# A graph network on one core: node MLP and last layer norm placed among the sums over runs of the second layer

### What does this kernel compute?

```python
N, E, D = 12500, 212500, 64          # nodes, edges, features
x = layernorm(x + L0(x, src, dst, edge_attr))
x = layernorm(x + L1(x, src, dst, edge_weight))
# L1:
msg = x[src] * edge_weight[:, None]
agg = segment_sum(msg, dst)
h = relu((agg + x) @ W1 + b1)
return h @ W2 + b2                   # the node MLP
```

### What does the change do?

It does five things.

1. The node MLP, the residual, the layer norm and the store to `out` of a group are issued in `run_sums`. A helper `in_step(now, stages)` issues a part of group `g` when the loop stands at `c = last block of g + lag`. Lags on PE: 3 transposes, 4 product with `W1`, 5 product with `W2`. Lags on DVE: 7 residual, 8 mean, 9 subtract the mean, 11 sum of squares, 12 reciprocal and scale. On POOL the bias `b2` is added to `x1` with lag 0. After step 97 the loops go on, for 5 steps on PE and 12 on DVE, with these parts alone.
2. The MLP has its own PSUM tiles (`ps_rank`, `ps_cnt`, `ps_agg0`) and keeps the squares in `rest`. ACT runs its parts group by group, and SP the 13 stores.
3. A gather waits for the product that read its buffer, and is issued ahead of the wait for the reduction.
4. `node_mlp` remains for the other value of the flag. With these inputs it is one more stage that is jumped over.
5. `center`, `sum_squares`, `root`, `scale`, `square` and `in_turn` are defined earlier in the file, and two of them take a tile for the squares.

```diff
...
+        def sum_squares(e, at, squares=None):
+            return e.tensor_reduce(stat[0][:, at], tmp[:, at, :] if squares is None else squares, AX.X, ALU.add)
...
+        def square(e, at, squares=None):
+            return e.activation(tmp[:, at, :] if squares is None else squares, agg[:, at, :], ACT.Square)
...
         def run_sums():
             own = stage_sems(1)
+            d_, b_, tr, ev, h1, re, f2, f1, cen, sq, var, rt, nrm, o_ = (own(f"u_{k}") for k in (
+                "d", "b", "tr", "ev", "h1", "re", "f2", "f1", "cen", "sq", "var", "rt", "nrm", "o"))
+            G = -(-NB // T)
+            real = [slice(g * T, min((g + 1) * T, NB)) for g in range(G)]
+            pairs = [-(-(r.stop - r.start) // 2) for r in real]
+            squares = [rest[:, 0:(r.stop - r.start) * D].rearrange("p (b d) -> p b d", d=D) for r in real]
+            ps_in, ps_mid, ps_out = ps_rank, ps_cnt, ps_agg[0]
+            def in_step(now, stages):
+                for lag, stage in stages:
+                    for g in range(G):
+                        if real[g].stop - 1 + lag == now:
+                            stage(g)
             R = 5
             size = RUN * SW // 2
             at = P * RUN + RUN
...
             pl, oh, mm, red, ad = (own(f"t_{k}") for k in ("pl", "oh", "mm", "red", "ad"))
             gate = only_if(near_i, True)
             with nc.Block() as block:
-                block.sync(lambda e: clear_stage(e, 0))
+                @block.sync
+                @cleared(0)
+                @gate
+                def _(e):
+                    r = out.rearrange("(b p) d -> p b d", p=P)
+                    for g in range(G):
+                        e.wait_ge(nrm, g + 1)
+                        e.dma_start(r[:, real[g], :], agg[:, real[g], :]).then_inc(o_, 16)
+                    e.wait_ge(o_, 16 * G)
+                @block.scalar
+                @gate
+                def _(e):
+                    def node_rows(g):
+                        e.wait_ge(h1, g)
+                        e.wait_ge(tr, g + 1)
+                        e.activation(in_t[:, 0:pairs[g] * P], ps_in[:, 0:pairs[g] * P], ACT.Copy).then_inc(ev, 1)
+                    def hidden(g):
+                        e.wait_ge(f2, g)
+                        e.wait_ge(h1, g + 1)
+                        e.activation(hid_t[:, 0:pairs[g] * P], ps_mid[:, 0:pairs[g] * P], ACT.Relu, bias=wts["b1"][:, 0:1]).then_inc(re, 1)
+                    def square_(g):
+                        e.wait_ge(var, g)
+                        e.wait_ge(cen, g + 1)
+                        square(e, real[g], squares[g]).then_inc(sq, 1)
+                    def root_(g):
+                        e.wait_ge(var, g + 1)
+                        root(e, real[g]).then_inc(rt, 1)
+                    for g in range(G):
+                        node_rows(g)
+                        hidden(g)
+                        if g < G - 2:
+                            square_(g)
+                            root_(g)
+                    for g in range(max(G - 2, 0), G):
+                        square_(g)
+                        root_(g)
                 @block.gpsimd
                 @gate
                 def _(e):
+                    def biased(g):
+                        e.wait_ge(ad, real[g].stop)
+                        e.tensor_tensor(x1[:, real[g], :], x1[:, real[g], :],
+                                        wts["b2"][:, None, :].broadcast_to([P, real[g].stop - real[g].start, D]), ALU.add).then_inc(b_, 1)
                     def gather(c):
                         if c >= R:
                             e.wait_ge(mm, c - R + 1)
...
                     for c in range(R):
                         gather(c)
                     for c in range(NB):
+                        if c + R < NB:
+                            gather(c + R)
                         e.wait_ge(red, c + 1)
                         e.tensor_tensor(agg[:, c, :], agg[:, c, :], x1[:, c, :], ALU.add).then_inc(ad, 1)
-                        if c + R < NB:
-                            gather(c + R)
+                        in_step(c, ((0, biased),))
                 @block.vector
                 @gate
                 def _(e):
+                    step = stepper(e, d_)
                     e.memset(agg[:, NB:NBP, :], 0.0)
+                    def add_(g):
+                        e.wait_ge(f2, g + 1)
+                        e.wait_ge(b_, g + 1)
+                        step(e.tensor_tensor(agg[:, real[g], :],
+                                             ps_out[:, 0:(real[g].stop - real[g].start) * D].rearrange("p (t d) -> p t d", d=D),
+                                             x1[:, real[g], :], ALU.add))
+                        e.sem_inc(f1, 1)
+                    def mean_(g):
+                        mean = stat[0][:, real[g]]
+                        step(e.tensor_reduce(mean, agg[:, real[g], :], AX.X, ALU.add))
+                        step(e.tensor_scalar(mean, mean, 1.0 / D, None, ALU.mult))
+                    def center_(g):
+                        a, mean = agg[:, real[g], :], stat[0][:, real[g]]
+                        e.tensor_tensor(a, a, mean.unsqueeze(2).broadcast_to([P, a.shape[1], D]), ALU.subtract).then_inc(cen, 1)
+                    def sum_(g):
+                        e.wait_ge(sq, g + 1)
+                        sum_squares(e, real[g], squares[g]).then_inc(var, 1)
+                    def scale_(g):
+                        e.wait_ge(rt, g + 1)
+                        scale(e, step, agg, real[g]).then_inc(nrm, 1)
+                    last_part = ((7, add_), (8, mean_), (9, center_), (11, sum_), (12, scale_))
                     def sums(c):
                         e.wait_ge(mm, c + 1)
...
                                         iota_rep[:, :, :], ALU.is_equal).then_inc(oh, 1)
                         if c:
                             sums(c - 1)
+                        in_step(c, last_part)
                     sums(NB - 1)
+                    for c in range(NB, NB + 12):
+                        in_step(c, last_part)
                 @block.tensor
                 @gate
                 def _(e):
+                    def transposes(g):
+                        e.wait_ge(ev, g)
+                        e.wait_ge(ad, real[g].stop)
+                        for k in range(pairs[g]):
+                            pair = agg[:, g * T + 2 * k:g * T + 2 * k + 2, :].rearrange("p b d -> p (b d)")
+                            last = e.transpose(ps_in[:, k * P:(k + 1) * P], pair, ident[:, :])
+                        last.then_inc(tr, 1)
+                    def first_product(g):
+                        e.wait_ge(re, g)
+                        e.wait_ge(ev, g + 1)
+                        e.matmul(ps_mid[:, 0:pairs[g] * P], wts["w1"][:, :], in_t[:, 0:pairs[g] * P], start=True, stop=True).then_inc(h1, 1)
+                    def second_product(g):
+                        e.wait_ge(f1, g)
+                        e.wait_ge(re, g + 1)
+                        for k in range(pairs[g]):
+                            last = e.matmul(ps_out[:, k * P:(k + 1) * P], hid_t[:, k * P:(k + 1) * P],
+                                            wts["w2"][:, :], start=True, stop=True)
+                        last.then_inc(f2, 1)
+                    mlp = ((3, transposes), (4, first_product), (5, second_product))
                     for c in range(NB):
                         e.wait_ge(oh, c + 1)
                         if c >= 4:
...
                             last = e.matmul(ps_sum[c % 4][:, 0:PARTS * D], places[c % 2][:, :, t],
                                             ring_b[c % R][:, t, 0:PARTS * D], start=(t == 0), stop=(t == RUN - 1))
                         last.then_inc(mm, 1)
+                        in_step(c, mlp)
+                    for c in range(NB, NB + 5):
+                        in_step(c, mlp)
         def reduce_rows(layer):
...
             blocks = [slice(g * T, (g + 1) * T) for g in range(G)]
             real = [slice(g * T, min((g + 1) * T, NB)) for g in range(G)]
+            gate = only_if(near_i, False)
             with nc.Block() as block:
                 @block.gpsimd
+                @gate
                 def _(e):
                     for g in range(G):
                         e.tensor_tensor(x1[:, blocks[g], :], x1[:, blocks[g], :],
...
```

42 lines of the change are left out of this document (21 added, 21 removed).

### What does the profiler show before the change?

One profiled execution on the slowest core, in us unless ns is written; L12 is line 12 of the kernel. 1 busy time (PEld: TensorE's weight loads), 2 busy tenths in 40 slices (PEclk: granted clock), 3 DMA queues, 4 the chain that ended last, 5 costly groups with the idle time before them and its releaser, 6 DMA issues. The chain is left out here.

```text
span 3564.8 us, 48965 instructions
## 1 busy us (share of the span) xinstructions
PE 2006.6 (56%) x14483; PEld 1275.7 (36%) x14483; DVE 2622.9 (74%) x4729; ACT 878.2 (25%) x1649; POOL 2245.0 (63%) x2224
## 2 busy tenths in 40 slices
PE   2465655555555556555556555267406666657775
PEld 2122222222222222222222222167405555556673
DVE  5577777767777777777777677376789999977776
ACT  3122222222222222222222222011125555520003
POOL 0377777777777777777777777432365555556552
PEclk8787787888887877888887788599855555579998
DMA  9533233232333333332332332389508999989991
GB/s 310 147 101 93 91 103 91 91 103 91 91 103 90 96 96 93 95 100 90 97 97 91 97 97 72 114 334 349 221 29 284 305 305 306 305 337 391 404 401 43
DMA packets 219404, 601.78 MB, mean 169 GB/s; under 512 B 96175, under 2 KB 113455, under 8 KB 206615
## 3 DMA queue, kind: packets, MB, share of 16 engines
q1 hardware_dynamic: 147914, 385.44, 33.7%
q0 software_dynamic: 67488, 210.15, 16.0%
q10 hardware_dynamic: 3861, 4.33, 0.4%
HBM read 403.92 MB, written 195.84 MB: 168 GB/s over the span
## 5 line engine op out<-in xcount | busy, mean ns | idle before, releaser
L1085 POOL DMA_INDIRECT region_rows<-x_space,pos x1664 | 1627.6, 978 | 531.3 <-issue 505.8
L943 PE MATMUL ps_cnt<-ident,rest 128*128 128x128 f32 x832 | 183.2, 361 | 780.6 <-DVE rest L1027 780.6
L871 ACT CAST x_space<-ps_cnt 128x512 bf16<-128x512 f32 x208 | 121.7, 585 | 1455.9 <-PE ps_cnt L943 1455.9
L943 PEld LDWEIGHTS ps_cnt<-ident,rest 128*128 128x128 f32 x832 | 120.4, 181 | 957.6 <-issue 957.6
L1016 DVE TENSOR_REDUCE rank<-masked 128x8 f32<-128x784 f32 x208 | 323.3, 1554 | 21.4
L996 DVE COPY x_space<-edges_space 128x16 f32 (+1 forms) x208 | 38.4, 184 | 328.6 <-DMA region_rows<-x_space,pos 328.3
L1491 POOL TENSOR_TENSOR agg<-x_space,agg 128x576 f32<-128x576 f32 x131 | 179.4, 1369 | 143.6 <-ACT agg L1471 143.0
L929 PE MATMUL ps_fx<-window,x_space 128*64 128x512 bf16 x1248 | 245.3, 514 | 0.0
L1032 DVE TENSOR_TENSOR ps_agg<-ps_cnt,x_space 128x512 f32<-128x512 f32 x208 | 145.4, 699 | 134.9 <-ACT x_space L871 134.9
L1455 PE MATMUL ps_th<-tmp_space,x_space 128*128 128x64 bf16 x2646 | 143.2, 230 | 177.8 <-DVE x_space L1419 177.8
L906 PE MATMUL ps_th<-x_space,w_wf 128*128 128x512 f32 x416 | 227.5, 631 | 9.5 <-DMA x_space<-rbf 9.5
(11 more groups left out here) (247 smaller groups left out, 4600.6 us busy)
## 6 DMA issues: line engine op xcount, KB each, us to landing
tmp_space<-region_rows SPq DMA_DIRECT2D x98, 882.0 KB, 6.5
run_rows<-agg SPq DMA_DIRECT2D x98, 873.0 KB, 4.8
x_space<-key_rows SPq DMA_DIRECT2D x98, 576.0 KB, 5.8
x_space<-rbf SPq DMA_DIRECT2D x104, 512.0 KB, 3.7
tmp_space<-rel_rows SPq DMA_DIRECT2D x104, 512.0 KB
region_rows<-x_space,pos POOLq DMA_INDIRECT x1664, 2.3
region_rows<-x_space SPq DMA_DIRECT2D x1, 14259.0 KB, 82.0
x_space<-part_rows SPq DMA_DIRECT2D x208, 48.0 KB, 2.3
```

Of the source, the lines that this page charges most:

```text
L943: last = e.transpose(ps_cnt[:, t * P:(t + 1) * P], product[:, t * P:(t + 1) * P], ident[:, :])
L1085: e.indirect_dma_start(out=region_rows, out_offset=bass.IndirectOffsetOnAxis(ap=pos[j][:, t:t + 1], axis=0), in_=rows_f[j][:, t, :], in_of ...
```

### How fast was the old version?

| | us |
|---|---|
| median of 3 runs | 3567.65 (3563.93 to 3575.3) |
| the profiled execution, its own time | 3566.6 |
| its span, first to last instruction | 3564.8 |
| first mask L1547 of `run_sums` starts | 3163.3 |
| last reduction L1541 ends | 3483.8 |
| first instructions of `node_mlp` (PE, POOL) | 3502.0 |
| last DVE instruction ends | 3561.7 |

### What happened to the run time?

Change in run time: -1.1%.

The changed kernel takes **3529.78 us** (median of 4 runs, 3525.55 to 3533.02). The kernel before, run beside it on the same chip, takes 3565.79 us (3562.32 to 3575.3). The ratio is 0.9894 with a 95% interval of 0.9871 to 0.9917: 36 us, or 1.1%, less. The forecast of 3528 us and its range hold.

The account below looks back on a forecast made before the run. Transfers were taken to bound `run_sums` and DVE `node_mlp`. Removing 62.8 us and adding 7 (stretch), 11.3 (drain), 3.1 (last store) and 3 (jump) gave -38.4 us against 3566.6: 3528 us, range 3516 to 3537.

Parts of the forecast that it names:

- 98 steps: The stretch of `run_sums` from first mask to last reduction, 320.5 us before: +7 us, between +2 and +12.
- drain: MLP and norm of the last two groups (10 blocks) behind the last step, not hidden: 11.3 us, bounds 8 and 17.
- last store, jumps kept, sixth jump: After the drain: 3.1 us for the last store, 17.85 us of jumps kept, +3 us for one more stage jumped over.
- The gathers themselves need 311 us, so the floor is 322.5.: DMA in the 98 steps: 0.97 x 320.5 us for gathers plus 11.6 us of stores, 2 us more than now.
- The earlier gather should lift the share a little.: DMA queue in `run_sums`: a gather can come 1.5 us earlier, lifting the DMA share from 0.97 to 0.98 or 0.99.
- zero as long as that queue is not empty: POOL in `run_sums`: 13 bias additions of 1.35 us delay gathers, but five buffers cover it, so no cost.
- The five buffers absorb: DVE in `run_sums`: a step with a norm part lasts 3.3 us against 3.27 for the transfers, which the buffers cover.
- PE, 5.0 us a group: PE in `run_sums`: transposes and both products, 60 us for 12 groups, making 302 of 320.5 us as a high bound.
- Stores: DMA in `run_sums`: 1.16 us a group, ten among the gathers, 11.6 us of work on the bounding resource.
- DVE-bound (3541 us): Rival: in the 98 steps DVE becomes the bound, +20 us on the stretch, 3541 us; chance 0.22.
- Nothing for the stores (3512): Rival: stores cost nothing and earlier gathers fill every gap, the stretch falls to 311 us, 3512 us; chance 0.08.
- POOL-bound, slower (3600): Rival: POOL's fixed order becomes the bound in `run_sums`, +79 us on the stretch, 3600 us; chance 0.04.

Follow-up runs that it names:

- r1: The changed kernel again without an edit: 3534.02 us, ratio 0.9891 to the kernel before.
- e9: The changed kernel with the wait for the last store moved from `run_sums` to the end of the last, jumped-over stage: 3533.62 us, ratio 0.9894.
- e5: The kernel before with 13 of 26 rows of every gather, so half the bytes, and buffers cleared first: 3528.15 us, one execution.
- e12: The changed kernel without DVE's mean, difference, sum of squares and scale, the residual and all signals kept: 3533.88 us, ratio 0.9901.
- e2: The kernel before with the gathers alone moved ahead of the addition, `node_mlp` still its own stage: 3560.13 us, ratio 0.9971.
- e13: e9 with residual and bias added by PE as products with the identity, and a group's parts one to two steps later: 3511.82 us, ratio 0.9841.
- e6: The changed kernel without POOL's 13 additions of `b2`: 3520.86 us, ratio 0.9851.
- e7: The changed kernel with a group's DVE parts in two steps (three parts, then two) in place of five: 3545.43 us, ratio 0.994.
- e3: The changed kernel without the stores of the first ten groups: 3524.88 us, ratio 0.9872.
- e4: The changed kernel with 13 of 26 rows of every gather, so half the bytes, and buffers cleared first: 3526.02 us, one execution.
- e1: The changed kernel with gathers issued behind the reduction and addition again, the MLP placement alone: 3545.04 us, ratio 0.9925.
- e10: The changed kernel with POOL's additions of `x1` made once a group (13) in place of once a block (98): 3540.66 us, ratio 0.9929.

### Why was the prediction right, point by point?

| term | predicted | measured |
|---|---|---|
| 98 steps | +7 | +4.1; +11.9 in r1, +8.7 in e9 |
| drain | 11.3 | 11.4 |
| last store, jumps kept, sixth jump | 3.1 + 17.85 + 3 = 24.0 | 19.6 (r1 19.9) |
| sum | -38.4 | -36.0 by medians |

- **Where the time went.** Between the two profiles the span falls by 41.0 us. The work up to the first mask, unchanged, came 4.9 us later, the stretch is 4.1 us longer, and 81.0 us behind the last reduction (3483.8 to 3564.8) became 31.0. 4.9 + 4.1 - 50.0 = -41.0. The medians give -36.0, 5 us apart from the profiles; the forecast of -38.4 lies between them.
- **"Transfers bound `run_sums`, DVE about 85 us free."** Right. e5 puts the engines' own need at 258 us, and e12 shows the norm work of DVE hidden. (The 3.2 us for PE that I read from the earlier trace rows are one PSUM group's; the other's are 2.3 more. It changes nothing.) DVE's wait for gathers fell to 43.8 us (51.7 in r1), with 30 to 50 forecast, and its busy time is 277.5 us, with 280 forecast.
- **The stretch, +7 us.** The size is right to the spread of profiles, its parts are not. It is a balance of -10.5 us (early gathers, e2) and some +18.7 (the MLP), where my sum implies about -3 to -6 (a share of 0.98 or 0.99 in place of 0.97) and up to +12, all of it for the stores. Two misses in opposite directions cancelled, and that is luck.
- **"The gathers themselves need 311 us, so the floor is 322.5."** A step that failed. It took the busy share times the length for a fixed need. e2 moves the same gathers in 310.0 us, and e13 moves them with the ten stores in 311.7, 11 us under that floor. The time that the same packets take is no constant of this stage, and +2 us was not the least that the change could cost.
- **"The earlier gather should lift the share a little."** The direction was right, the size was not. The share went from 0.97 to 0.98 (e2), as I said, but the same bytes came at 404 in place of 391 GB/s: 10.5 us, where one point of share is 3. I had looked for the gain in the share, which left room for 1 to 3 points of 100.
- **POOL: bias additions "zero as long as that queue is not empty".** The step that failed on the other side of the balance. e6 puts them at 6 to 15 us. By its rows they lengthen themselves (1951 ns), DVE's steps and the gathers behind them (1552 against 1191 ns); how these share the price was not tried apart. I had the mutual hold-up in the text and counted it in a rival alone.
- **"The five buffers absorb" a long step.** For one part a step nothing speaks against it (e12); with two or three parts in a step 17 us are lost (e7).
- **PE, 5.0 us a group.** PE's busy time rose by 20.4 us in 11 groups, 1.9 us each (by the rows of the three parts 30.6 us, 2.7 each), and DVE waited 4.5 us for it, no more than before (5.3). The means that I had added hold the slow first groups and overlap in time.
- **Stores.** 1.16 us each was right (11.7 us for ten). That they raise the floor by as much is not borne out: 0.7 to 8 us (e3), and e13 holds them in 311.7 us.
- **Drain.** 11.3 against 11.4, with parts that miss. Up to the residual of the last full group 4.8 us pass, not 6.0 (PE 5.0 + ACT 1.4 - 0.4); from there to the end of DVE 6.7 us, not 5.3 (3.8 + 1.5). The two groups' parts alternate on DVE, which waits 0.36 to 0.37 us for each root:

```profile
3497.55 0.69 DVE L1633 TENSOR_TENSOR agg<-ps_agg,x_space 128x512 f32<-128x512 f32 x1 [2.86 <-PE ps_agg L1698]
...
3503.93 0.29 DVE L1512 TENSOR_TENSOR agg<-agg,stat 128x128 f32<-128x128 f32 x1
```

- **Jumps.** Over-estimated: store and six jumps take 19.6 us, less 3.1 for the store 16.5, where five took 17.85. A sixth jump of +3 us did not show. Both figures are single readings, and the 3.1 us of the store were not measured again: SP waits 1.4 us for it now.
- **Rivals.** DVE-bound (3541 us): not reached, though e4 shows it 24 us away. Nothing for the stores (3512): no, by 18 us, and e13 gets there by another way. POOL-bound, slower (3600): its mechanism is there (a bias addition of up to 2.84 us with gathers of 2.70 and 2.48 behind it), but lasts two or three steps, and POOL catches up as the text against it said. No change: no.

### What carries over to other kernels?

When a stage is bound by transfers, issue each one on the release of its own buffer and on nothing else, and judge the result by the time that the same bytes take, not by the DMA share; then fill the idle engine with another stage's work in short pieces, one to a step. Count what an inserted instruction does to its neighbours, not only its own busy time: 13 two-input additions on POOL beside DVE's two-input work cost 6 to 15 us here, and the norm work that was moved on DVE nothing that shows. Such an addition can go to PE as a product with the identity, where PE has room.

### What did the runs show of the hardware?

**The DMA share did not tell full from nearly full.** In the kernel before, three windows of 10 us by stretch:

```profile
3190.00:3200.00 10.00, 7.47 (x84) 6.93 (x82) 7.56 (x11) 0.00 (x0) 4.12 (x7) 1.00 1.01 425
3250.00:3260.00 10.00, 7.68 (x84) 6.96 (x82) 7.99 (x10) 0.00 (x0) 9.44 (x7) 1.00 0.97 366
3340.00:3350.00 10.00, 8.05 (x90) 7.48 (x88) 8.09 (x10) 0.00 (x0) 4.65 (x7) 1.00 1.02 422
```

At a share of 0.97 to 1.02 between 366 and 425 GB/s were moved, and the slow window is the one in which POOL is busy for 9.44 of 10 us, its gathers lying inside DVE's one-hots (issued at 3252.39, 3255.61 and 3258.60, they take 2.70, 2.48 and 2.69 us, as those of the earlier trace rows do). Over whole stretches the share runs from 0.95 (e7) to 1.00 (e13), the throughput (with the same bytes, the length told another way) from 370 to 411 GB/s, and a mean issue (into `tmp_space`) of 1053 ns goes with 411 GB/s (e13), 1191 with 402 (e6), 1272 with 404 (e2), 1539 with 391 (before), 1552 with 394 (after), 1568 with 389 (e9), 1735 with 385 (r1), 1759 with 375 (e1). Three runs fall out of this row: e10 (1349 ns, 379 GB/s) and e7 (1437, 370), where engines hold the stretch up, and e12 (1356, 384), for which no reason is known. That a slow issue causes the lower throughput is argued, not shown, and how the engines can be busy and move less stays open.

**Gathers and `tensor_tensor`.** A gather whose issue falls under L1669 takes 2.48 or 2.70 us, one that has begun ahead of it 1.01 us. The Trainium skill, page "SBUF — State Buffer", section "Who interferes with whom", reports that `tensor_tensor` did not stall a GpSimd-issued DMA; these rows speak against that for an indirect one, and the measurement decides. The exclusive lock that the same section states agrees with them, and with e10, where DVE's one-hot beside POOL's addition takes 3.00 us in place of 1.89.

**An early gather moves a collision.** With gathers on the products, POOL's small addition starts under the one-hot more often: its mean went from 373 ns before to 958 (670 in r1; 1459 in e2), busy POOL from 176 to 257 us (253 in e2, which has no bias additions), and the kernel got faster. An addition that is late delays a group of the MLP; a gather that is late delays everything.
